# Node stages of a graph network joined into two pipelines, and the edge logits made beside GIN

## What was changed

Three things are moved. `equivariant_to_attention` replaces three phases by one: pairs of blocks (`UNITS`) are turned, multiplied, gated, added and counted while the next pair is on TensorE; the norm is split in two parts (16 and 9 blocks), its scaling goes to ScalarE, and keys and values are stored by quads of blocks as they come; the queries follow last. `attention_to_gat` does the same for the division, the two norms and the sources of the first GAT layer; x + beta is made at the start of the attention loop's phase. The edge logits are made by `EdgeLogits` inside GIN's phase, ahead of VectorE's loop, with their loads at the head of the queue. `RowNorm`, `QUADS` and `PARTS` are those that GIN's node stage uses already. The 0.5 * MUL ** -0.5 of the skip is folded into the species masks, and the queries lie in the same buffer as the sums.

```diff
+class EdgeLogits:            # the arithmetic of edge_logits, unchanged; a_t ... bank as there
+    def load(self, sp):      # 24 loads, one semaphore
+        for n, (w, a_src, a_dst, we, ae, bias, gamma, beta) in enumerate(self.layers):
+            sp.dma_start(self.we_t[:, n, :], we).then_inc(self.loaded, 16)
+            sp.dma_start(self.ae_t[:, n, :], row_of(ae, 3)).then_inc(self.loaded, 16)
+            sp.dma_start(m.gat_w[:, n, 0:D], w).then_inc(self.loaded, 16)
...
@@ sum_neighbours
         @block.sync
         def _(sp):
+            logits.load(sp)
             for tile, source in ((m.x[:, :, :], table.rearrange("(b p) f -> p b f", p=LANES)), (m.gin_w[:, 0, :], w1),
...
             pe.sem_inc(summed, CREDIT)
+            logits.pe(pe)
...
             dve.wait_ge(ramp_ready, 1)
+            logits.dve(dve)
             chain = Chain(dve, base_step)
             dve.wait_ge(loaded, 16 * 9)
@@
-def equivariant_nodes(nc, m): ...
-def attention_weights(nc, m, wq, bq, wk, bk, wv, bv): ...
-def attention_sources(nc, m, table): ...
+UNITS = [range(b, min(b + 2, BLOCKS)) for b in range(0, BLOCKS, 2)]
+
+def equivariant_to_attention(nc, m, table, wq, bq, wk, bk, wv, bv):
...
+        @block.sync
+        def _(sp):
+            for n, (weights, bias) in enumerate(((wq, bq), (wk, bk), (wv, bv))):
+                sp.dma_start(raw[:, n, :], weights).then_inc(weights_in, 16)
+                sp.dma_start(qkv_bias[:, n * D:(n + 1) * D], row_of(bias, LANES)).then_inc(weights_in, 16)
+            for q, blocks in enumerate(QUADS):
+                sp.wait_ge(kv_ready, units_of(q)[-1] + 1)
+                sp.dma_start(table[columns_of(blocks), :].rearrange("(b p) f -> p b f", p=LANES), kv[:, at(blocks), :])\
+                    .then_inc(stored, 16)
+            sp.wait_ge(stored, 16 * len(QUADS))
...
+        @block.tensor
+        def _(pe):
...
+            for u in range(len(UNITS) + 1):
+                if u < len(UNITS):
+                    turn_sums(u)
+                if u >= 1:
+                    down(u - 1)
+            pe.wait_ge(weights_in, 16 * 6)
+            for n in range(3):
+                last = pe.transpose(banks[:, 6, n * D:(n + 1) * D], raw[:, n, :], m.ident[:, :])
+            last.then_inc(weights_turned, 1)
+            turn_x(0)
+            pe.wait_ge(weights_ready, 1)
+            for q in range(len(QUADS)):
+                if q + 1 < len(QUADS):
+                    turn_x(q + 1)
+                pe.wait_ge(feat_ready, q + 1)
+                for u in units_of(q):
+                    keys_and_values(u)
+            pe.wait_ge(g_ready, len(UNITS))
+            for q in range(len(QUADS)):
+                queries(q)
...
+        @block.scalar
+        def _(act):
...
+            for u in range(len(UNITS) + 2):
+                if u < len(UNITS):
+                    copy_sums(u)
+                if u >= 2:
+                    silu(u - 2)
+            for part, quads in enumerate(PARTS):
+                norm.roots(act, part, blocks_of(quads))
+                for q in quads:
+                    for b in QUADS[q]:
+                        last = norm.apply(act, b, m.x[:, b, :], m.x[:, b, :])
+                    last.then_inc(applied, 1)
...
+            for u in range(len(UNITS) + 2):
+                if u < len(UNITS):
+                    add_skip(u)
+                if u >= 2:
+                    last = add_out(u - 2)
+                    if u - 2 == first_end:
+                        norm.variances(dve, blocks_of(PARTS[0]), last)
+            norm.variances(dve, blocks_of(PARTS[1]), last)
+            norm.shifts(dve, 0, blocks_of(PARTS[0]))
...
@@ attention_messages
             dve.memset(m.acc[:, :, 0:wide], 0.0).then_inc(cleared, 1)
             dve.tensor_copy(own[:, 0:LANES], m.ramp[:, 1:1 + LANES]).then_inc(ramp_ready, 1)
+            dve.wait_ge(loaded, 32)
+            dve.tensor_tensor(m.x_beta[:, :, :], m.x[:, :, :], per_column(beta_t[:, :]), ALU.add).then_inc(x_shifted, 1)
             dve.wait_ge(cleared, 1)
             dve.wait_ge(ramp_ready, 1)
+            dve.wait_ge(x_shifted, 1)
@@
-def attention_nodes(nc, m, gamma, beta): ...
-def edge_logits(nc, m, layers): ...
-def gat_sources(nc, m, table): ...
+def attention_to_gat(nc, m, table):
...
+            for q in PARTS[0]:
+                last = divide(q)
+            first.variances(dve, a, last)
+            divide(4)
+            first.shifts(dve, 0, a)
+            divide(5)
+            first.variances(dve, b, divide(6))
+            finish(0)
+            first.shifts(dve, 1, b)
+            for q in range(1, 4):
+                last = finish(q)
+            second.variances(dve, a, last)
+            finish(4)
+            second.shifts(dve, 0, a)
+            finish(5)
+            second.variances(dve, b, finish(6))
+            sources.take_dve(dve, 0)
+            second.shifts(dve, 1, b)
...
+            for part, quads in enumerate(PARTS):
+                first.roots(act, part, blocks_of(quads))
+                for q in quads:
+                    for b in QUADS[q]:
+                        last = first.apply(act, b, r[:, b, :], r[:, b, :])
+                    last.then_inc(once, 1)
+            second.roots(act, 0, blocks_of(PARTS[0]))
...
@@ the buffers
-        m.acc = sbuf("acc", [LANES, BLOCKS, 2 * D])
+        sums_and_queries = sbuf("acc", [LANES, BLOCKS, 2 * D + HEADS])
+        m.acc, m.query = sums_and_queries[:, :, 0:2 * D], sums_and_queries[:, :, D + HEADS:]
```

More of the change, by code:

```diff
@@ L669, in sum_neighbours @@
+def sum_neighbours(nc, m, table, eps, w1, b1, w2, b2, gamma, beta, equivariant, species, layers):
     with Phase(nc, "gin") as ph:
@@ L680, in sum_neighbours @@
         ramp_ready = ph.sem("ramp_ready")
+        logits = EdgeLogits(ph, m, layers)
         block = ph.block()
@@ L754, in per_column @@
     return row.unsqueeze(1).to_broadcast([LANES, BLOCKS, D])
[L757 to L787, removed]
 class RowNorm:
@@ L1027, in _ @@
             sp.wait_ge(stored, 16 * len(QUADS))
[L1030 to L1103, removed]
@@ L1324, in _ @@
                 (1, select_skip)], DEEP)
-def equivariant_nodes(nc, m):
+UNITS = [range(b, min(b + 2, BLOCKS)) for b in range(0, BLOCKS, 2)]
+def equivariant_to_attention(nc, m, table, wq, bq, wk, bk, wv, bv):
     with Phase(nc, "equivariant_nodes") as ph:
[L1330 to L1334, removed]
+        (weights_turned, weights_ready, sums_turned, sums_ready, down_summed, g_ready, gates_ready, counted, step, applied,
+         x_turned, feat_ready, kv_summed, kv_ready, query_summed, query_ready, stored, weights_in) = (
+            ph.sem(n) for n in ("weights_turned", "weights_ready", "sums_turned", "sums_ready", "down_summed", "g_ready",
+                                "gates_ready", "counted", "step", "applied", "x_turned", "feat_ready", "kv_summed",
+                                "kv_ready", "query_summed", "query_ready", "stored", "weights_in"))
+        g = m.skip
+        out = ph.sbuf("out", [LANES, 2, 2, D])
+        gate = ph.sbuf("gate", [LANES, 2, 2, MUL])
+        xt = ph.sbuf("xt", [D, 2, 4, LANES])
+        kv = ph.sbuf("kv", [LANES, BLOCKS, 2 * D])
+        norm = RowNorm(ph, "norm", 1e-5)
+        raw = ph.sbuf("raw", [D, 3, D])
+        qkv = ph.sbuf("qkv", [D, 3 * D])
+        qkv_bias = ph.sbuf("qkv_bias", [LANES, 3 * D])
+        banks = ph.psum("banks", [128, 8, 512])
@@ new lines, in down_bank, with x_bank, kv_bank, query_bank @@
+        def down_bank(u):
+            return banks[0:LANES, 2 + u % 2, 0:len(UNITS[u]) * SKIP].rearrange("p (b f) -> p b f", f=SKIP)
+        def x_bank(q):
+            return banks[:, 4 + q % 2, 0:len(QUADS[q]) * LANES]
+        def kv_bank(u):
+            return banks[0:LANES, 6 + u % 2, 0:len(UNITS[u]) * 2 * D].rearrange("p (b f) -> p b f", f=2 * D)
+        def query_bank(q):
+            return banks[0:LANES, q % 4, 0:len(QUADS[q]) * D].rearrange("p (b f) -> p b f", f=D)
+        def units_of(q):
+            return [u for u, blocks in enumerate(UNITS) if blocks[0] in QUADS[q]]
@@ new lines, in at @@
+        def at(blocks):
+            return slice(blocks[0], blocks[-1] + 1)
+        @block.sync
[8 more added lines that the diff above has]
+            sp.wait_ge(stored, 16 * len(QUADS))
@@ new lines, in _, with turn_sums, down, turn_x @@
+        @block.tensor
+        def _(pe):
+            def turn_sums(u):
+                if u >= 2:
+                    pe.wait_ge(sums_ready, u - 1)
+                for j, b in enumerate(UNITS[u]):
+                    for c in range(2):
+                        last = pe.transpose(sums_bank(u)[:, (2 * j + c) * LANES:(2 * j + c + 1) * LANES],
+                                            m.acc[:, b, c * D:(c + 1) * D], m.ident[0:LANES, 0:LANES])
+                last.then_inc(sums_turned, 1)
+            def down(u):
+                pe.wait_ge(sums_ready, u + 1)
+                if u >= 2:
+                    pe.wait_ge(g_ready, u - 1)
```

(209 more changed lines are left out.)

311 lines of the change are left out of this document (92 added, 219 removed).

## The program it belongs to

```python
x = _layernorm(x + gin(x))            # sum of neighbours, two 128x128 products
x = _layernorm(x + equivariant(x))    # messages, then per node:
    # g = 0.5 * (S @ W_down * scale + skip);  out = [silu(g_s), g_v * silu(gates)]
x = _layernorm(x + attention(x))      # q of the sender, k and v of the receiver, 8 heads
    # att = exp(clip(q.k / 4));  out = layernorm(sum(att * v) / (sum(att) + 1e-8) + x) * gamma + beta
x = _layernorm(x + gat3(x))           # three GAT layers; per layer:
    # h = x @ W;  al_s, al_d = h @ a_src, h @ a_dst
    # al_e = edge_attr @ We @ a_edge  (depends on inputs only);  softmax over the edges of a node
```

## Where the time went without the edit

| what | value |
|---|---|
| median of 3 runs | 7966.45 us (7966.27 to 7967.26) |
| profiled execution, its own time | 7956.15 us |
| its span in the trace | 7954.9 us |
| busy TensorE / VectorE / ScalarE / GpSimd | 68% / 69% / 28% / 69% |
| 3,328 gathers of attention and GAT, GpSimd busy | 786.4 + 2355.4 us |
| 832 gathers of GIN, first to last start | 1104.1 to 2143.9 us |

### One profiled run, no edit

The page is one execution under the profiler, slowest core; times in us unless marked ns, Lnnn a source line. Parts: engine busy times, 40 slices in busy tenths (PEclk is TensorE's granted clock), DMA queues, the critical chain, the costliest instruction groups (busy, mean ns, idle before and its releaser), DMA issues. The chain is left out here.

```text
span 7954.9 us, 155956 instructions
## 1 busy us (share of the span) xinstructions
PE 5444.8 (68%) x27495; PEld 4329.6 (54%) x27496; DVE 5504.7 (69%) x17417; ACT 2208.2 (28%) x9010; POOL 5508.8 (69%) x5788
## 2 busy tenths in 40 slices
PE   0299714444488888656676468888688888677776
PEld 0144313333344444345555367778687877577775
DVE  9999812222378888656666767777677777677776
ACT  0288700000121111112222123333333333333333
POOL 4777767777667777347777457777477777477774
PEclk9999855555578888779989767777677777677887
DMA  1000021111111111023333222222122222122221
GB/s 72 6 7 7 7 71 53 52 53 53 42 53 51 51 51 51 27 84 105 105 105 105 65 50 53 53 53 54 43 54 53 53 54 53 44 54 54 55 54 42
DMA packets 230699, 427.85 MB, mean 54 GB/s; under 512 B 99064, under 2 KB 136277, under 8 KB 229717
## 3 DMA queue, kind: packets, MB, share of 16 engines
q0 software_dynamic: 198080, 391.01, 18.5%
q1 hardware_dynamic: 32261, 31.52, 1.2%
q10 hardware_dynamic: 144, 3.41, 0.1%
HBM read 401.07 MB, written 24.49 MB: 53 GB/s over the span
## 5 line engine op out<-in xcount | busy, mean ns | idle before, releaser
L567 POOL DMA_INDIRECT gat_rows<-gat_table,gat_index x2496 | 2355.4, 944 | 1031.8 <-issue 687.2
L567 POOL DMA_INDIRECT attention_rows<-attention_table,attention_index x832 | 786.4, 945 | 426.7 <-issue 252.2
L567 POOL DMA_INDIRECT equivariant_rows<-equivariant_table,equivariant_index x832 | 808.1, 971 | 309.2 <-issue 247.1
L629 PE MATMUL gat_sums<-gat_rows,gat_weighted 128*125 128x129 f32 x4992 | 997.7, 364 | 19.9 <-DVE gat_weighted L2055 10.8
L374 POOL DMA_INDIRECT edges_by_receiver<-record,index x781 | 761.7, 975 | 313.7 <-issue 236.9
L567 POOL DMA_INDIRECT gin_rows<-in_x,gin_index x832 | 787.5, 947 | 275.6 <-issue 253.0
L629 PE MATMUL gin_sums<-gin_rows,gin_onehot 128*125 128x128 f32 x1664 | 423.8, 433 | 776.3 <-DMA gin_rows<-in_x,gin_index 577.8
L629 PEld LDWEIGHTS gat_sums<-gat_rows,gat_weighted 128*125 128x125 f32 x4992 | 902.4, 269 | 83.8 <-DVE gat_weighted L2055 81.7
L1936 PE MATMUL gat_turned_bank<-ident,gat_other 128*125 128x128 f32 x2496 | 544.5, 352 | 526.1 <-DVE gat_other L1984 523.7
L629 PEld LDWEIGHTS gin_sums<-gin_rows,gin_onehot 128*125 128x125 f32 x1664 | 363.2, 321 | 837.0 <-DMA gin_rows<-in_x,gin_index 636.6
L1952 PEld LDWEIGHTS gat_terms_bank<-node_terms,gat_turned 125*128 125x128 f32 x4992 | 788.1, 240 | 0.0
(11 more groups left out here) (368 smaller groups left out, 10666.8 us busy)
## 6 DMA issues: line engine op xcount, KB each, us to landing
gat_rows<-gat_table,gat_index POOLq DMA_INDIRECT x2496
gin_rows<-in_x,gin_index POOLq DMA_INDIRECT x832, 2.5
equivariant_rows<-equivariant_table,equivariant_index POOLq DMA_INDIRECT x832, 2.5
attention_rows<-attention_table,attention_index POOLq DMA_INDIRECT x832
edges_by_receiver<-record,index POOLq DMA_INDIRECT x782, 2.1
records<-edges_by_receiver SPq DMA_DIRECT2D x1, 6656.0 KB
gat_table<-h SPq DMA_DIRECT2D x12, 380.9 KB
edges_by_receiver<-records SPq DMA_DIRECT2D x1, 3328.0 KB, 18.9
```

The source lines that it names most:

```text
L567: pool.indirect_dma_start(out=rows[:, j, :], out_offset=None, in_=table, in_offset=bass.IndirectOffsetOnAxis(ap=index[:, j:j + 1], axis=0))\
L629: last = pe.matmul(sums_of_pair(s % 2, j // PAIR), left(j), right(j), start=j % PAIR == 0, stop=j % PAIR == PAIR - 1)
```

## A guess before measuring

Where the change acts, one serial chain of VectorE passes, store and next gather between edge loops was taken to set the end. 84 - 3.5 + 58 - 11 = 127, less 4 gives 123 saved: 7843 us, between 7818 and 7872.

## Measured

The kernel now needs 1.6% less time.

| | before | after |
|---|---|---|
| median | 7966.36 us (4 runs, 7959.35 to 7967.26) | 7830.71 us (4 runs, 7828.74 to 7834.1) |
| ratio after / before | | 0.9837 (95% interval 0.9824 to 0.9849) |
| span of the profiled execution | 7954.9 us | 7832.7 us |
| GIN, first gather to last gather | 1039.8 us | 1045.7 us |
| equivariant loop, first gather to end of last sum | 1070.6 us | 1072.0 us |

The kernel became 136 us faster by the medians and 122 us by the two profiled spans. The stretches account for the 122: -85.8 and -53.2, against +5.9 in GIN, +5.7 at the start of the attention phase, and about +5 in other places. The remaining 13 us lie between executions of the same kernel: the profiled one of the kernel before took 7956.15 us, 10 us under the median of the four timed ones, and the profiled one of the kernel after, 7834.1 us, was the slowest of its four, 3 us above their median.

The account below looks back on a forecast made before the run.

Parts of the forecast that it names:

- First stretch: From the last equivariant sum to the memset opening the attention phase: 160 us would become about 76, so 84 saved.
- The loop over blocks: Between equivariant and attention loops: blocks still pass at 1.5 us each, now with gate, residual and statistics beside it: 37 us.
- Root, shift and first quad: After the block loop, ahead of the first attention store: root and shift about 4 us, the first quad some 7.
- The store: Of 3.2 MB ahead of the attention loop: starts with the first quad, again 27 to 28 us, since its bandwidth stays.
- Second stretch: From the last attention sum to the memset opening the GAT phase: 119 us would become about 61, so 58 saved, edge logits included.
- The logits: Edge logits, between the attention and GAT loops before the change: about 30 us of the 119 us there, moved into GIN.
- x + beta: Residual with beta, one pass ahead of the first attention gather: gives 3.5 us back.
- GIN: Logits' 24 loads delay the nodes' load about 10 us; 11 us charged, since GpSimd's gathers pace the loop and do not catch up.
- eight groups gathered ahead: In GIN: groups gathered in advance cover 40 us, which before the change was just enough.
- Fine waits: Between engines: 4 us taken off the summed saving of 127 us.

## Looking back

### Why the prediction was right in direction and size, and where its steps missed

The prediction was 7843 us, by 84 saved between the equivariant and the attention loop, 58 between attention and GAT, 3.5 lost to x + beta, 11 lost in GIN, and 4 for fine waits. The measured time is 7830.71 us against 7966.36 before. That the sum comes to 123, beside 122 in the two profiled spans, is partly luck: the second stretch and x + beta brought 7 us less than forecast, GIN cost 5 us less, and the first stretch brought 2 us more.

**Main cause.** The edge loops kept their times (attention 1049.7 and 1049.6 us, the GAT layers 3256.2 and 3257.3 us); what became short is the serial work on nodes between them, from 160.0 to 74.2 us ahead of the attention loop and from 119.1 to 65.9 us ahead of the GAT layers. With the three phases between the equivariant and the attention loop put back alone, the kernel took 7915.02 us, 84 us more than the changed one; with the edge logits put back as a phase of their own, 24 us more; with the old node stages after attention put back alone, 17 us more. These add up to 125, but they carry the spread of whole-kernel times (the kernel before had a median of 7952.63 us beside them and 7966.36 us beside the changed one). The stretches in the traces do not: 78.7 us, 25.1 us (30.6 less 5.5 in GIN) and 17.5 us, which is 121 of the 122 between the two profiled spans.

**First stretch, 84 forecast, 85.8 measured.** The size was right, with errors in its terms that cancel. The loop over blocks was put at 37 us, because blocks were taken to pass at 1.5 us each in the kernel before (its trace gives 1.61); it took 29.8 us (3294.3 to 3324.1). Before, a block waited for a chain of copy, turn, copy and product from engine to engine; with pairs and two banks in flight only VectorE's own 1.71 us per pair is left, after 7.4 us in which the pipeline fills. Root, shift and first quad came to 10 us for 11. The store was put at 27 to 28 us and took 33: seven pieces begin early, but the bytes are the same, and the DMA engines moved 73 GB/s in the first 4 us and 111 GB/s from 3338 to 3362, where a single store moved 121. With a single store after the last values the stretch took 81.0 us in place of 74.2; so the overlap gave 6.8 us. The rest lies in the work ahead of the store, which came 130.8 us after the last sum before the change and 51.8 us after it with the single store. This work was joined into one pipeline, its statistics take one instruction per block, its scaling went to ScalarE, and the queries follow behind the keys and values; what each of these brought was not tried apart. The change in TensorE's clock moves this term too: the old stage of keys, values and queries took 49 us at a granted clock of 0.67 in one execution and 42 us at 0.90 in another.

**Second stretch, 58 forecast, 53.2 measured.** The stretch was to take 61 us and took 65.9: the first store can start only 43.6 us after the last sum, once ScalarE has scaled 16 blocks and copied their four quads, and from there it is 22 us to the next phase, most of it the store of 1.6 MB. The logits were put at about 30 us of the old stretch, and that was right (30.6 us when put back). What was put too high is the rest, the pipeline of division, norms and sources: 28 us by forecast, 23 measured, from 89.1 us with the old passes to 65.9.

**x + beta, 3.5 forecast, 5.7 measured.** The pass takes 3.49 us, but it waits 2.1 us for the load of beta, which starts with the phase; the prediction left that wait out. So the joining of the second stretch nets 17 us.

**GIN, 11 lost by forecast, 5.9 measured.** The step named a real cause: the load of the nodes is issued behind the 24 loads of the logits, 10.4 us later than before (1114.43 in place of 1104.01). With the 832-wide multiplications and additions of the logits taken out and the loads left, VectorE had its data at 1145.10 in place of 1134.29, GpSimd waited 9.3 us for a free buffer, and GIN took 1046.4 us, as long as in the changed kernel (1045.7). What missed is the forecast that the eight groups gathered ahead had been just enough before: the first sums were in at about 1141.5, and GpSimd came to the buffer that they free at 1146.6. So about 5 of the 10 us were to spare, and the price is near 6 and not 11.

In the changed kernel that wait never shows, since the gathers issued beside the wide passes took 1.1 to 2.0 us in place of 0.94 and brought GpSimd to the buffer after it was free. Two causes of about equal size overlap, and taking the wide passes away uncovered the late loads. VectorE itself is as late: the logits first wait 9.8 us for their own loads and end only at 1143.9, so part of the old idle time could not be used. Only with the logits back in a phase of their own, and all of this gone, did GIN return to 1040.2 us; what the loads taken away alone would bring was not tried.

**Fine waits, 4 forecast.** No such loss was found as a term of its own; the stretches above hold the waits between engines of the new pipelines. About 5 us appear in other places, none over 2 us: 1.4 in the equivariant loop, 1.1 in the GAT gathers, 1.9 behind the last gather.

**The last 13 us.** The profiled spans differ by 122.2 us and the medians by 135.6. Of this, 10 us are the kernel before, whose profiled execution was faster than its median, and 3 us the kernel after, whose profiled execution was slower. The equivariant loop, whose code is the same everywhere, took 1066.4 to 1076.8 us in seven profiled executions, and the kernel before took 7947 to 7967 us in all its runs. What sets it in a single execution was not tried; differences of 10 us between single runs of this kernel are no verdict.

### What to carry to other kernels

Between two loops that are paced by gathers, what counts is the serial chain from the last sum to the first gather: find its length, and join its passes so that one engine paces them, before working on the overlap of its store, which brought 6.8 us of 86 here. Work moved into an engine's idle time is not free where the loads it needs go ahead of others, or where it runs beside GpSimd's gathers; both have to be priced, and here about the larger was paid, not the sum.

To judge such a change, compare stretches between fixed instructions in the traces: an execution's own time wanders by more than the smaller effects here.

### What the runs showed of the hardware that was not expected

Some of VectorE's passes over SBUF lengthen gathers issued by GpSimd: 1.1 to 2.0 us in place of 0.94 beside 832-wide multiply and multiply-add passes, and 3.81 us beside the 3.49 us addition of two SBUF operands on 125x3200 (one gather took 3.47 us there before the change also). Beside the reduction of 2.75 us a gather took 0.94 us. With the 832-wide multiplications and additions left out no gather took over 0.98 us; none was issued beside the 3.49 us addition then, since GpSimd was waiting.

The Trainium skill, page "SBUF — State Buffer", section "Who interferes with whom", says that copies, casts and scalar operations of VectorE can hold the port pair that GpSimd needs to write descriptors, and that a reduction never does; the 0.94 us beside the reduction agrees. The same section has an addition with both inputs in SBUF contend with a GpSimd instruction that reads SBUF, and, as an inference, not with the writing of descriptors. A gather here takes its index from a buffer in SBUF, so the 3.81 us agree with the first; that it was this read which waited is not shown.

Two stores ran at different rates: 3.2 MB in rows of 1 KB at about 115 GB/s (27.7 us for one store, start and end included; 121 GB/s in its middle), 1.6 MB in rows of 520 B and five pieces at 85 GB/s (between 4476 and 4488 of the profiled execution after the change). Whether the row length is the cause was not tried.
